# An LSTM with a mixture of experts behind it: the gates' products of x made in the first 32 steps and kept in DRAM

### What is the reference?

```python
# 32 sequences of 128 steps, D = H = 128
xW = einsum('ntd,dk->tnk', x, Wx) + b            # the gates' products of x, all four gates
def step((h, c), xw_t):
    a = xw_t + h @ Wh                            # 32 x 512
    i, f, o = sigmoid(a[:, :H]), sigmoid(a[:, H:2*H]), sigmoid(a[:, 2*H:3*H])
    g = tanh(a[:, 3*H:])
    c = f * c + i * g
    h = o * tanh(c)
hs = scan(step, (cond, 0), xW)                   # 4096 rows of 128
normed = hs * rsqrt(mean(hs**2) + 1e-08) * norm_weight
shared = relu(normed @ sw1 + sb1) @ sw2 + sb2    # 128 -> 512 -> 128
probs = sigmoid(normed @ router_w.T)             # 8 experts, the best 2 of each row, weights normalised
routed = sum over the 2 chosen e of w[e] * (relu(normed @ ew1[e] + eb1[e]) @ ew2[e] + eb2[e])
out = x + shared + routed
```

### What does the change do?

The products of x for groups 2 to 31 are made in steps 2 to 32: in step s TensorE transposes x of group s (through `z_ps`), in step s + 1 it starts a bank of `eo_ps` with the bias and adds four products, and in step s + 2 ACT copies that bank out. Groups 2 and 3 go straight to the two `ring` buffers. Groups 4 to 31 go to one of two stage buffers (the raw weights' tiles, no longer needed), and SyncE stores each in DRAM (`x_part`, 256 KB). Later SyncE fetches group g into its ring buffer about two groups ahead, and in the third step of the group before, ACT copies it into the gates' bank. The products of groups 0 and 1 are made at the start. The order of the input loads is changed too.

```diff
@@ -185,15 +185,36 @@
     return s // GS - 1 if s % GS == 0 and 0 < s <= T else None
 
 
-def turns_x(s):
-    g = s // GS + 2
-    return g if s % GS == 3 and g < G else None
-
-
-def primes(s):
+FIRST_EARLY = 2
+STAGES, RING = 2, 2
+
+
+def early_turn(s):
+
+    return s if FIRST_EARLY <= s < G else None
+
+
+def early_product(s):
+    return early_turn(s - 1)
+
+
+def early_take(s):
+    return early_turn(s - 2)
+
+
+def kept(g):
+
+    return g < FIRST_EARLY + RING
+
+
+def fills_bank(s):
 
     g = s // GS + 1
-    return (g, s % GS) if g < G else None
+    return g if s % GS == 2 and FIRST_EARLY <= g < G else None
+
+
+def fetch_step(g):
+    return max(GS * (g - 1 - RING) + 3, g + 4)
 
 
 class Uses:
@@ -207,8 +228,6 @@
             for c in range(NC):
                 if PLAN.count[c] == s:
                     self.order.append(("counts", c))
-            if turns_x(s) is not None:
-                self.order.append(("x", turns_x(s)))
 
     def of(self, name, i):
         return self.order.index((name, i))
@@ -260,6 +279,8 @@
         w1, w1_at = blocks("w1")
         w2, w2_at = blocks("w2")
         wx_raw, wh_raw = sb("wx_raw", [D, GATES * D]), sb("wh_raw", [D, GATES * D])
+        stage = [wx_raw, wh_raw]
+        ring = [sb(f"ring{i}", [D, GATES * D]) for i in range(RING)]
         wx, wh = sb("wx", [D, GATES * D]), sb("wh", [D, GATES * D])
         wh_parts = sb("wh_parts", [D, 2, GATES * D], F16)
 
@@ -358,6 +379,7 @@
 
         x_sorted = [nc.dram_tensor(f"x_sorted{i}", (tiles(i) * 128, 2 * D), F16, kind="Internal").ap() for i in range(NC)]
         x_rows = nc.dram_tensor("x_rows", (G * 128, 2 * D), F16, kind="Internal").ap()
+        x_part = [nc.dram_tensor(f"x_part{g}", (D, GATES * D), F32, kind="Internal").ap() for g in range(G)]
         eo_sorted = [nc.dram_tensor(f"eo_sorted{i}", (tiles(i) * 128, D), F32, kind="Internal").ap() for i in range(NC)]
 
 
@@ -396,6 +422,13 @@
         UNITS = 9
         ROUTE = 21
 
+        def staged_before(slot, g):
+
+            return sum(i % STAGES == slot and not kept(i) for i in range(FIRST_EARLY, g))
+
+        def fetched_before(slot, g):
+            return sum(i % RING == slot and not kept(i) for i in range(FIRST_EARLY, g))
+
         block = ctx.enter_context(nc.Block())
 
         def step_cols(s):
@@ -424,6 +457,11 @@
                 part = slice(half * E // 2, (half + 1) * E // 2)
                 sp.dma_start(w1_raw[:, part, :], ew1[part, :, :].rearrange("e d m -> d e m")).then_inc(s_w1_in, 16)
             load_x(3)
+            load_x(4)
+            for e in (SHARED, *range(E)):
+                sp.dma_start(w2_raw(slice(e, e + 1))[:, 0, :, :],
+                             (sw2 if e == SHARED else ew2[e]).rearrange("(k p) o -> p k o", p=128)).then_inc(s_w2_in, 16)
+            load_x(5)
             for p in range(3):
                 rows = slice(32 * p, 32 * p + KT)
                 sp.dma_start(b_raw[rows, 0:E, :], eb1.rearrange("e (k m) -> k e m", k=KT)).then_inc(s_rows_in, 16)
@@ -431,15 +469,19 @@
                 row = slice(32 * p, 32 * p + 1)
                 sp.dma_start(b_raw[row, ROW_B2:ROW_B2 + E, :], eb2.rearrange("(a e) m -> a e m", a=1)).then_inc(s_rows_in, 16)
                 sp.dma_start(b_raw[row, ROW_B2 + SHARED, :], sb2.rearrange("(a m) -> a m", a=1)).then_inc(s_rows_in, 16)
-            for e in (SHARED, *range(E)):
-                sp.dma_start(w2_raw(slice(e, e + 1))[:, 0, :, :],
-                             (sw2 if e == SHARED else ew2[e]).rearrange("(k p) o -> p k o", p=128)).then_inc(s_w2_in, 16)
-            load_x(4)
             sp.wait_ge(s_consts, 2)
-            load_x(5)
             load_x(6)
 
             for s in range(PLAN.end):
+                g = early_take(s)
+                if g is not None and not kept(g):
+                    sp.wait_ge(s_early_taken, g - FIRST_EARLY + 1)
+                    sp.dma_start(x_part[g], stage[g % STAGES][:, :]).then_inc(s_stage[g % STAGES], 16)
+                for g in range(FIRST_EARLY + RING, G):
+                    if fetch_step(g) == s:
+                        sp.wait_ge(s_stage[g % STAGES], 16 * staged_before(g % STAGES, min(G, s - 1)))
+                        sp.wait_ge(s_bank, g - RING - FIRST_EARLY + 1)
+                        sp.dma_start(ring[g % RING][:, :], x_part[g]).then_inc(s_ring[g % RING], 16)
                 if s in ZERO_AT:
                     c = ZERO_AT.index(s)
                     sp.dma_start(x_sorted[c].rearrange("(u p) d -> p u d", p=128),
@@ -589,6 +631,23 @@
                     act.wait_ge(s_rms, g + 1)
                     act.wait_ge(s_raw, g + 1)
                     nc.scalar.mul(x_row[:, g, 0, :], misc_ps[:, 0:D], rms[:, g:g + 1]).then_inc(s_hi, 1)
+                g = early_take(s)
+                if g is not None:
+                    act.wait_ge(s_early, g - FIRST_EARLY + 1)
+                    if kept(g):
+                        into = ring[g % RING]
+                    else:
+                        into = stage[g % STAGES]
+                        if g == FIRST_EARLY + RING:
+                            act.wait_ge(s_wx, 1)
+                            act.wait_ge(s_wh, 1)
+                        wait(act, s_stage[g % STAGES], 16 * staged_before(g % STAGES, g))
+                    nc.scalar.copy(into[:, :], eo_ps[g % 2][:, :]).then_inc(s_early_taken, 1)
+                g = early_turn(s)
+                if g is not None:
+                    act.wait_ge(s_early_turned, g - FIRST_EARLY + 1)
+                    wait(act, s_early, g - FIRST_EARLY - 1)
+                    nc.scalar.copy(x_t[g % 2][:, :], z_ps[0][:, 0:128]).then_inc(s_early_x, 1)
                 if s in PLAN.unit_at:
                     relu(*PLAN.unit_at[s])
                 if s in PLAN.out_at and not PLAN.out_at[s].shared:
@@ -596,10 +655,14 @@
                 g = turns_rows(s - 1)
                 if g is not None:
                     nc.scalar.activation(probs[:, g, :], raw_logits[:, g, :], ACT.Sigmoid, scale=rms[:, g:g + 1]).then_inc(s_probs, 1)
-                g = turns_x(s)
+                g = fills_bank(s)
                 if g is not None:
-                    act.wait_ge(s_misc, MISC.of("x", g) + 1)
-                    nc.scalar.copy(x_t[g % 2][:, :], misc_ps[:, 0:128]).then_inc(s_misc_read, 1)
+                    if kept(g):
+                        act.wait_ge(s_early_taken, g - FIRST_EARLY + 1)
+                    else:
+                        act.wait_ge(s_ring[g % RING], 16 * fetched_before(g % RING, g + 1))
+                    act.wait_ge(s_gates_act, GS * (g - 1))
+                    nc.scalar.copy(gate_ps[g % 2][:, :], ring[g % RING][:, :]).then_inc(s_bank, 1)
                 for j in part_step(s, 0):
                     part = PARTS[j]
                     act.wait_ge(s_rows_in, 12 * 16)
@@ -912,14 +975,15 @@
 
         @block.tensor
         def _(pe):
-            def start_bank(g):
-
-                nc.tensor.matmul(gate_ps[g % 2][:, :], bias[:, ROW_B, :], picks[:, :, :].rearrange("p k c -> p (k c)"),
+            def start_bank(bank):
+                nc.tensor.matmul(bank[:, :], bias[:, ROW_B, :], picks[:, :, :].rearrange("p k c -> p (k c)"),
                                  start=True, stop=False, skip_group_check=True)
 
-            def add_x(g, k):
-                nc.tensor.matmul(gate_ps[g % 2][:, k * 128:(k + 1) * 128], wx[:, k * D:(k + 1) * D], x_t[g % 2][:, :],
-                                 start=False, stop=False, skip_group_check=True)
+            def add_x(bank, g):
+                for k in range(GATES):
+                    last = nc.tensor.matmul(bank[:, k * 128:(k + 1) * 128], wx[:, k * D:(k + 1) * D], x_t[g % 2][:, :],
+                                            start=False, stop=False, skip_group_check=True)
+                return last
 
             pe.wait_ge(s_const_step, 2)
             pe.wait_ge(s_given_in, 48)
@@ -932,11 +996,31 @@
             nc.tensor.transpose(z_ps[0][:, 0:128], x_all[:, 1, :], ident[:, :]).then_inc(s_setup_ps, 1)
             pe.wait_ge(s_bias, GATE_ROW)
             pe.wait_ge(s_picks, 1)
-            start_bank(0)
+            start_bank(gate_ps[0])
             pe.wait_ge(s_wx, 1)
             pe.wait_ge(s_xt01, 1)
-            for k in range(GATES):
-                add_x(0, k)
+            add_x(gate_ps[0], 0)
+
+            def early(s):
+
+                if s == 0:
+                    pe.wait_ge(s_xt01, 2)
+                    start_bank(gate_ps[1])
+                    add_x(gate_ps[1], 1)
+                g = early_turn(s)
+                if g is not None:
+                    batch = [i for i, (a, z) in enumerate(X_BATCHES) if a <= g < z][0]
+                    pe.wait_ge(s_x[batch], 16 * (X_BATCHES[batch][1] - X_BATCHES[batch][0]))
+                    wait(pe, s_early_x, g - FIRST_EARLY)
+                    nc.tensor.transpose(z_ps[0][:, 0:128], x_all[:, g, :], ident[:, :]).then_inc(s_early_turned, 1)
+                g = early_product(s)
```

(33 more changed lines are left out.)

### What did one profiled run look like?

One profiled execution on the slowest core, in us unless ns is written; L12 is line 12 of the kernel. 1 busy time (PEld: TensorE's weight loads), 2 busy tenths in 40 slices (PEclk: granted clock), 3 DMA queues, 4 the chain that ended last, 5 costly groups with the idle time before them and its releaser, 6 DMA issues.

```text
span 443.0 us, 14462 instructions
## 1 busy us (share of the span) xinstructions
PE 356.3 (80%) x5396; PEld 312.0 (70%) x5396; DVE 317.1 (72%) x1277; ACT 214.9 (49%) x626; POOL 156.0 (35%) x246
## 2 busy tenths in 40 slices
PE   3766665777756898999997799999979999999900
PEld 2545454567634787999986698988968989999900
DVE  6588777897987488777789876688798746644531
ACT  2343435745766445666554366655645434444400
POOL 5010100012562004710671076373004777400771
PEclk9999999996965799999999999999998999999975
DMA  4572480092114022732542144424313564642341
GB/s 158 189 212 87 134 194 2 24 288 89 38 37 108 1 48 57 134 75 50 100 90 67 49 116 105 90 57 96 81 43 73 146 129 111 146 109 61 86 129 31
DMA packets 83772, 42.51 MB, mean 96 GB/s; under 512 B 37843, under 2 KB 80247, under 8 KB 83706
## 3 DMA queue, kind: packets, MB, share of 16 engines
q1 hardware_dynamic: 79322, 32.68, 31.0%
q0 software_dynamic: 4096, 8.40, 6.8%
q10 hardware_dynamic: 288, 0.52, 0.3%
HBM read 11.63 MB, written 21.36 MB: 74 GB/s over the span
## 4 chain that ended last, share of the span: by engine, by line
PE 51%; DVE 29%; ACT 9%; issue 6%; DMA 3%; POOL 1%; DVEq 0%; POOLq 0%
PE gate_ps L961 6%; PE z_ps L1053 6%; PE z_ps L1056 5%; PE z_ps L1057 5%; PE z_ps L1060 5%; PE eo_ps L1089 5%; PE eo_ps L1085 5%; PE eo_ps L1086 5%; DVE h_lo L854 4%; ACT tanh_c L586 4%; DVE uv L881 4%; DVE gates L884 3%; PE gate_ps L921 3%; DVE h_a L889 3%; ACT gates L577 3%
## 5 line engine op out<-in xcount | busy, mean ns | idle before, releaser
L854 DVE SCALAR_TENSOR_TENSOR h_lo<-z_ps,h_hi 128x512 f16<-128x512 f32 x131 | 89.8, 685 | 32.4 <-ACT h_hi L565 32.4
L565 ACT ACTIVATE h_hi<-z_ps 128x512 f16<-128x512 f32 x131 | 77.5, 591 | 53.5 <-PE z_ps L1060 53.3
L1056 PE MATMUL z_ps<-x_parts,w 128*128 128x128 f16 x524 | 97.4, 223 | 0.0
L1060 PE MATMUL z_ps<-x_parts,w 128*128 128x128 f16 x524 | 97.0, 222 | 0.0
L1057 PE MATMUL z_ps<-x_parts,w 128*128 128x128 f16 x524 | 97.0, 222 | 0.0
L1085 PE MATMUL eo_ps<-w,h_hi 128*128 (+1 forms) x524 | 96.9, 221 | 0.0
L1089 PE MATMUL eo_ps<-w,h_lo 128*128 (+1 forms) x524 | 96.6, 221 | 0.1
L1086 PE MATMUL eo_ps<-w,h_hi 128*128 (+1 forms) x524 | 96.5, 221 | 0.0
L961 PEld LDWEIGHTS gate_ps<-h_a,wh_parts 128*128 128x128 f16 x1016 | 40.5, 100 | 62.3 <-DVE h_a L889 60.3
L528 POOL DMA_INDIRECT x_sorted<-x_row,place x64 | 63.6, 994 | 57.3 <-DVE place L837 40.0
L961 PE MATMUL gate_ps<-h_a,wh_parts 128*128 128x32 f16 x1016 | 47.3, 182 | 45.1 <-DVE h_a L889 45.0
(11 more groups left out here) (182 smaller groups left out, 690.0 us busy)
## 6 DMA issues: line engine op xcount, KB each, us to landing
eo_sorted<-taken SPq DMA_DIRECT2D x21, 256.0 KB
x_sorted<-zeros SPq DMA_DIRECT2D x3, 1472.0 KB, 8.2
x_all<-in_x_dram SPq DMA_DIRECT2D x32, 64.0 KB
w_raw<-in_L_ffn_ew_dram SPq DMA_DIRECT2D x2, 1024.0 KB, 7.7
x_rows<-x_row SPq DMA_DIRECT2D x8, 256.0 KB, 2.7
out_dram<-x_all SPq DMA_DIRECT2D x32, 64.0 KB
x_sorted<-zeros SPq DMA_DIRECT2D x1, 1216.0 KB, 12.2
hs<-in_L_ffn_ew_dram SPq DMA_DIRECT2D x4, 256.0 KB, 4.4
```

The source lines that it names most:

```text
L565: nc.scalar.activation(h_hi[u % H_SLOTS][:, :], z_ps[u % Z_SLOTS][:, :], ACT.Relu).then_inc(s_relu, 1)
L854: nc.vector.scalar_tensor_tensor(h_lo[u % H_SLOTS][:, :], z_ps[u % Z_SLOTS][:, :], 0.0, h_hi[u % H_SLOTS][:, :], ALU.max, ALU.subtract).th ...
L1056: nc.tensor.matmul(out_k, w1[0][k][:, e, :], parts[:, 0, cols], start=False, stop=False, skip_group_check=True)
L1060: last = nc.tensor.matmul(out_k, w1[1][k][:, e, :], parts[:, 0, cols], start=False, stop=(k == KT - 1), skip_group_check=True)
```

### What were the times without the change?

| | value |
|---|---|
| median of 3 runs | 448.67 us (445.06 to 449.55) |
| profiled execution, its time | 445.08 us |
| profiled execution, its span | 443.0 us |
| TensorE / DVE / ACT / POOL busy, whole span | 356.3 / 317.1 / 214.9 / 156.0 us |
| TensorE busy, 15 to 80 us | 42.41 of 65 us |
| TensorE / DVE / ACT busy, 160 to 320 us | 151.07 / 126.50 / 90.49 of 160 us |
| TensorE waits for h_a (weight load of the recurrence), 15 to 80 us | 29.3 us, 29 times |
| the same, 160 to 320 us | 6.6 us, 11 times |
| products of x, matmul records | 256, the last at 323.8 us |
| DMA, whole span | 42.51 MB, mean 96 GB/s |

### Did it help?

Slower: a run takes 3.8% more time than it did.

The changed kernel took 464.57 us (median of 4 runs, 462.98 to 465.83); the kernel before, run beside it, 447.5 us. The ratio is 1.0382, with a 95% interval of 1.0315 to 1.0449: slower by 3.8%. The profiled execution's span is 461.2 us, 18.2 us over the 443.0 us of before.

What follows compares the result with a forecast made beforehand. It took a serial chain of 128 steps, TensorE fuller in later steps with VectorE near, and early stores held behind SyncE's input loads: 449 - 14 + 4 + 18 + 10 = 467 us, range 448 to 480 (8 in 10).

Steps and rivals of the forecast that it cites:

- wait for the first store, in step 8: ACT, near 28 us, waits for group 4's store, issued after all input loads and landed near 48 us: 18 us lost.
- ACT's two copies a step, up to step 36: In the first 32 steps, where products are added, the two ACT copies cost about 4 us.
- the later steps, TensorE relieved: Over 92 later steps, about half of 0.3 us of TensorE work per 2.5 us step comes off: 14 us.
- the tail: Feed-forward units after the 128 recurrence steps; the forecast sum has no term for them.
- three waits at 10 us together: Later, a transposing load (6.8 us) and two zero fills (4.4 us to issue) between SyncE's stores, against two steps' slack: +10 us.
- the products nearly fit: In the first 32 steps, of 2 us each, TensorE idles, so the added products nearly fit there.
- The other side: Stores hold ACT only a few us, all 28 us of TensorE work comes off later steps: about 428 us; no own chance.

### Why was the prediction right in the total, and which term of it was off?

The prediction was 467 us (448 to 480) against a measured 464.57, on the right side. Its main step held. Some smaller terms were off and partly cancelled, and that the total came within 2.4 us is in part luck.

The main cause of the slowdown is the trip of the products through DRAM, and in it one wait. SyncE issues the first store of a stage buffer only after its last input load, at 45.35 us. ACT needs that buffer again in step 8 and waits for 18.09 us, until 49.95 us, and the recurrence stands still with it: one step of 19.84 us in place of 2.04. With the stores and fetches left out ("without DRAM" below) the kernel took 442.07 us, 22.5 us less than the changed kernel and about 1% less than the kernel before. Four buffers in place of two let the wait begin two steps later and end at the same time, 13.2 us long, and the kernel took 457.97 us.

Point by point, in the profiled executions, by the starts of the steps:

| term | forecast | measured | from |
|---|---|---|---|
| wait for the first store, in step 8 | +18 | +17.8 | step 8 to 9, 19.84 against 2.04 us |
| TensorE at half clock behind it | none | +1.8 | steps 9 to 16, 16.39 us against 14.64 us without DRAM |
| ACT's two copies a step, up to step 36 | +4 | +5.7 | the kernel without DRAM, 98.05 against 92.30 us |
| waits behind zero fills and the transposing load | +10 | +3.3 | steps 16 to 36, 53.23 against 49.94 us without DRAM |
| the later steps, TensorE relieved | -14 | -10.9 | step 36 to 124, 222.4 against 233.3 us |
| the tail | 0 | +1.2 | step 124 to the end |

The measured rows add up to 18.9 us, and the spans differ by 18.2: the kernel without DRAM, from which three rows are taken, reached step 8 0.7 us later than the changed kernel.

- The wait in step 8. The forecast had SyncE issue the first store only behind its input loads, near 45 us, and ACT wait for it from step 8 on. Both held; step 8 came 2.75 us later than the 28 us said, and the landing 2 us later than 48.
- The step that failed is "three waits at 10 us together". ACT's waits for stores after the first came to 2.8 us. It took the 6.8 us transposing load, seen at 55.3 us in the trace of before, for one that would stand between the stores. It was there early only because SyncE ran ahead of the other engines: before it SyncE had issued the zero fills of its steps 24 and 30, when the recurrence was in step 18. In the changed kernel SyncE is tied to the steps by the stores, and the load was issued at 110.45 us, behind all of them but two. The zero fills did hold stores. Behind that of step 24 a store took 3.4 us to issue in place of 0.32, and ACT waited 2.0 us for it; behind the next it took 2.3 us, and ACT waited 0.8 us.
- The clock was not in the sum. TensorE had idled 18 us and ran at granted clock 0.50 from 50 to 56 us: eight passes of one product took 1.92 us there and 1.06 us from 57 us on. At the higher level TensorE did not hold the early steps: without DRAM, steps 8 to 27 took 41.9 us, against 41.6 before. The forecast had the products nearly fit.
- The copies cost 5.7 us by step 36 and not 4, for which the forecast gave no working. Of this 3.4 us lies in steps 27 to 36 of the kernel without DRAM, where ACT also splits the expert weights: every step's tanh of the gates starts there without idle time of ACT before it. Between steps 8 and 27 they cost 0.3 us. The other 2.1 us stand before step 8 and were not traced to a line; kernels alike up to there reached step 8 between 30.6 and 31.6 us.
- The later steps. That about half of the 0.3 us a step would come off was right in kind: with the products of x alone left out of the kernel before, 7.2 us came off 88 steps, where 0.22 us a step would have been 19, and TensorE's matmuls waited 8.2 us for the state from DVE between 160 and 320 us, in place of 4.4 (19.7 us in the changed kernel). The size was 10.9 us, not 14. From step 60 to step 124 it was 9.35 us, 0.15 us a step as forecast. From step 36 to step 60 it was 1.6 us, 0.07 a step: TensorE was busy for only 49.7 of 68.7 us there before the change, and the forecast took the same gain for all steps.
- The other side, that the stores hold ACT by only a few us and 28 us come off, at 428 us, was wrong twice: the first store alone held ACT for 18.1 us, and 10.9 us came off. Even without DRAM the kernel took 442.07 us.

That SyncE's order makes the long wait was tested by its removal: with GpSimd issuing the stores the wait went, but only 8.3 us of it came back (456.25 us). Issued among the input loads, a store landed in about 4.9 us (median), and a buffer of two is wanted again in about 4.1. One more wait, of 2.9 us, came beside a zero fill. With four buffers as well the kernel took 451.53 us, and the one wait left, 7.1 us, was for the first fetch, which SyncE too issues only after its input loads, at 47.3 us. With the fetches on GpSimd that wait went and GpSimd's own row norms came late in its place (451.12 us), since GpSimd waited for stores to land before it could form them. Of the 9 us between this and the 442.07 us without DRAM, 8.6 lie before step 36; ACT's waits for the row norms (7.2 us) and two steps at half clock behind the longest of them (1.6 us) account for these. No run frees SyncE and GpSimd both of the fetches' waits, so that all 9 us are a matter of program order is not shown.

### What carries over to other kernels?

When a change gives an issuing engine something urgent, read its whole program from the top. What stands ahead of the new transfer, up to the time its last issue had in the trace before, is when the transfer starts, whether or not the DMA engines have room. Then ask how many buffers there are until its landing is needed, and check the way back as well as the way out, since the longer wait hides the shorter. A wait moved to another issuing engine holds what stands behind it there. A transfer seen early in a trace may be early only because its engine ran ahead; once tied to the steps, it moves.

### What did the runs show of the hardware that was not expected?

- Half clock after a wait is a cost of its own, and a much shorter wait brought about the same. After 18.1 us of idling, TensorE was granted 0.50 from 50 to 56 us, and the seven steps behind the wait took 1.8 us more than without it. With stores and fetches on GpSimd, the recurrence stopped for a wait of 4.3 us; TensorE was granted 0.52 from 47.6 to 54.0 us, and the two steps behind it took 1.6 us more.
- The landing of a 256 KB store depends on what runs beside it. Issued by GpSimd it took 4.8 and 5.0 us in the median (the two buffers) between 28 and 45 us, among the input loads, and 2.4 and 2.6 us between 58 and 72 us, after them. Issued by SyncE it took 3.0 and 2.2 us between 40 and 120 us.
- GpSimd issues such a store in 0.54 us and SyncE in 0.32 us, as long as nothing holds the queue; behind a zero fill of 1472 KB SyncE's issue took 3.41 us.
